# Starting the next image pair's first layer ahead of the second layer's attention: input in a different buffer, statistics in the warp, first taps in the gaps

## What was changed

The input of the next pair is loaded in the body into `xN`, the words of `h16` (L2's fp16 halves, free once L2's last offset convolution is done), not into `xP` after the attention. Its statistics (`gn0_stats`) are taken in VectorE's body, ahead of the last `l2_step`. In the head, the rest of `gn0` and ScalarE's normalisation come right after the key-value product of the attention; the buffer `S` that it fills is free by then because the denominators' spread `inv` has moved to the arena. Taps 0 to 4 of `l0_t8` are put between the steps of the attention and of L3's centres; taps 0 to 2 accumulate in `xN`, tap 3 moves the sum to `xP`, once the attention is through. The second denominators (`heads(v, 1)`) follow base blocks 0 and 1, where they preceded them. TensorE does L3's dots and norm groups 0 to 5 ahead of the attention proper, and one norm group after each of its later parts. The last full step is unrolled, as it loads no next pair. The diff, cut to its core:

```diff
--- before.py
+++ after.py
@@ -76,10 +76,10 @@
 PA_L1 = PA_TURNS + 2 * len(BLOCKS)
 PA_BASE = PA_L1 + NCH + KVR
 PA_DEN = PA_BASE + NCH * (4 + TURNS)
-DEN_USE = (PA_DEN - TURNS + 1, PA_DEN + 2)
+DEN_USE = (PA_DEN - TURNS + 1, PA_DEN + 6)
 NB = len(BLOCKS)
-PA_NUM = PA_DEN + 2
-PA_ATT = PA_NUM + 2 * NB
+NUM_USE = (PA_DEN + 1, PA_DEN + 3, PA_DEN + 6, PA_DEN + 8)
+PA_ATT = PA_DEN + 2 + 2 * NB
 ATT = [("num", 0), ("num", 1), ("proj", 0), ("num", 2), ("proj", 1), ("num", 3), ("proj", 2), ("proj", 3)]
 PA_USES = PA_ATT + 2 * len(ATT)
 PD_USES = 1 + 1 + 1 + 1 + 1 + 1
...
@@ -90,6 +90,7 @@
 VD_USES = 1 + 1 + 1 + 1 + 1 + 1 + 1 + 2 + 1 + 1 + 1 + 1
 T8_PE = 5
 T8_DVE = 25 - T8_PE
+MOVE_TAP = 3
 DVE_P_LINKS = 6 + T8_DVE
 DVE_V_LINKS = 462
 ACT_V_LINKS = 4
...
@@ -173,8 +174,6 @@
         hp = S[:, 0:L0H * L0W].rearrange("p (r c) -> p r c", c=L0W)
         heads_d = nc.dram_tensor("heads", (2, DROWS, CH), F32, kind="Internal").ap()
         s16 = S[:, :].bitcast(F16)
-        inv_f = S[:, 0:NCH * CH]
-        inv = inv_f.rearrange("p (c f) -> p c f", c=NCH)
         st = s16[:, 0:2 * SH * SW].rearrange("p (l r c) -> p l r c", l=2, c=SW)
         st_words = S[:, 0:SH * SW].rearrange("p (a r c) -> p a r c", a=2, c=SW // 2)
         t2f = sb("t2f", [P, T2H * T2W])
...
@@ -199,6 +198,7 @@
         hr = rc(hr_f[:, :], EW)
         h3 = hr_f[:, 0:N]
         h16 = sb("h16", [P, 2, H, W], F16)
+        xN = h16[:, :, :, :].bitcast(F32).rearrange("p l r c -> p (l r c)")
         off = sb("off", [P, 4, 2, SUB])
         x3 = off.rearrange("p a b f -> p (a b f)")
         av = sb("arena_v", [P, (4 * TAPS + 4) * SUB])
...
@@ -229,12 +223,21 @@
         umat = part(P, P)
         hsel = part(P, P)
         cbS = part(QPX, P)
+
+        inv_f = av[:, o[0]:o[0] + NCH * CH]
+        sim = part(QPX, NJ * NQ * S3)
+        pick = part(QPX, NJ * NQ * S3)
+        taken = part(QPX, NJ * NQ * 8)
+        top = part(QPX, NJ * NQ * 8)
+        hT3 = part(QPX, 2 * NQ * (P + 1)).rearrange("p (b q f) -> p b q f", b=2, q=NQ)
+        simT = part(P, NJ * QPX).rearrange("p (j f) -> p j f", j=NJ)
         hsm = part(P, P)
         hsT = part(P, P)
         ym = part(HC, P)
         tq = part(P, NQ * P).rearrange("p (q f) -> p q f", q=NQ)
         tt = part(P, P)
         ssr = part(P, 2)
+        inv = inv_f.rearrange("p (c f) -> p c f", c=NCH)
         assert o[0] <= (4 * TAPS + 4) * SUB, o[0]
         gmax = sb("gmax", [P, 2])
         gtop = sb("gtop", [1, 2])
...
@@ -350,10 +355,13 @@
                 if n == "qkv1_l":
                     sp.dma_start(su[n][C:P], a).then_inc(w_loaded.sem, 16)
 
-            def load(p):
-
-                sp.wait_ge(x2_ready.sem, x2_ready.at(p, 0))
-                sp.dma_start(xP[:, :], x_v[bass.ds(p, 1)].rearrange("a p f -> (a p) f")).then_inc(x_loaded.sem, 16)
+            def load(p, v=None):
+
+                if v is not None:
+                    sp.wait_ge(va.full.sem, va.full.at(v, NWIN * (2 * SUBR // OR) * 2))
+                else:
+                    sp.wait_ge(x_moved.sem, x_moved.at(p, 0))
+                sp.dma_start(xN, x_v[bass.ds(p, 1)].rearrange("a p f -> (a p) f")).then_inc(x_loaded.sem, 16)
 
             def heads(p, t):
 
...
@@ -376,21 +384,23 @@
                 sp.wait_ge(out_ready.sem, out_ready.at(u))
                 sp.dma_start(y_v[bass.ds(u, 1)].rearrange("a p f -> (a p) f"), x3).then_inc(stored.sem, 16)
 
-            def step(p, v, u):
+            def step(p, v, u, more=True):
                 if u is not None:
                     keep(u)
                 if v is not None:
                     heads(v, 0)
                     heads(v, 1)
-                if p is not None:
-                    load(p)
                 if u is not None:
                     store(u)
-
+                if p is not None and more:
+                    load(p + 1, v)
+
+            load(0)
             step(0, None, None)
             step(1, 0, None)
-            with sp.Fori(2, PAIRS) as s:
+            with sp.Fori(2, PAIRS - 1) as s:
                 step(s, s - 1, s - 2)
+            step(PAIRS - 1, PAIRS - 2, PAIRS - 3, more=False)
             step(None, PAIRS - 1, PAIRS - 2)
             step(None, None, PAIRS - 1)
             sp.wait_ge(stored.sem, stored.at(PAIRS, 0))
...
@@ -414,16 +424,19 @@
             for based in (pa.free, pd.free, va.free, vd.free, x2_ready, stored, kept):
                 pool.sem_inc(based.sem, based.base)
 
-            def border0(p, first=False):
-
-                if not first:
-                    pool.wait_ge(x2_ready.sem, x2_ready.at(p, 0))
+            def border0(p, v):
+
+                if v is not None:
+                    pool.wait_ge(kv_ready[1].sem, kv_ready[1].at(v))
                     settle(pool)
-                pool.memset(gram_f, 0.0)
                 pool.memset(hp[:, 0:L0R, :], 0.0)
                 pool.memset(hp[:, L0R + H:L0H, :], 0.0)
                 pool.memset(hp[:, L0R:L0R + H, 0:L0C], 0.0)
                 pool.memset(hp[:, L0R:L0R + H, L0C + W:L0W], 0.0).then_inc(hp_border.sem, 1)
+                if v is not None:
+                    pool.wait_ge(x2_ready.sem, x2_ready.at(v))
+                    settle(pool)
+                pool.memset(gram_f, 0.0).then_inc(gram_zero.sem, 1)
 
             def border1(p):
 
...
@@ -713,11 +729,11 @@
             def att_base(p, r):
 
                 tiles(p, r, [(kvm[:, 0, :], T2R, T2C, t2p)])
-                assert A.n == PA_NUM + 2 * (r + 1)
-
-            def l1_att(p):
-
-                for kind, r in ATT:
+                assert A.n == NUM_USE[r] + 2
+
+            def l1_att(p, between):
+
+                for k, (kind, r) in enumerate(ATT):
                     y0, n = BLOCKS[r]
                     if kind == "num":
                         tiles(p, r, [(kvm[:, 1, :], 0, 0, rc(qagg, W))])
...
@@ -725,7 +741,8 @@
                         pe.wait_ge(o_ready.sem, o_ready.at(p, NB + r + 1))
                         tiles(p, r, [(wt["proj_l"][:, 0, :], T2R, T2C, t2p),
                                      (wt["proj_l"][:, 1, :], -y0, 0, rc(o2[:, r % 2, 0:2 * n * W], W))])
-                assert (A.n, D.n) == (PA_USES, PD_USES), (A.n, D.n)
+                    between(k)
+                assert A.n == PA_USES, A.n
 
             def gn2(v):
                 VD.n = 0
...
@@ -904,26 +921,34 @@
             def head(p, v, u):
 
                 if v is not None:
+                    att_base(v, 0)
+                    att_base(v, 1)
+                if p is not None:
+                    gn0(p)
+                if v is not None:
                     heads(v, 1)
-                    for r in range(2):
-                        att_base(v, r)
                 if u is not None:
                     l3_centres(u)
                 if v is not None:
-                    for r in range(2, NB):
-                        att_base(v, r)
+                    att_base(v, 2)
+                    att_base(v, 3)
                 if u is not None:
                     l3_through(u)
-                if v is not None:
-                    l1_att(v)
-                if u is not None:
                     l3_dots(u)
-                    for g in range(4):
+                    for g in range(6):
                         l3_norm(u, g)
-                if p is not None:
-                    gn0(p)
-                if u is not None:
-                    for g in range(4, 2 * NJ + 1):
+
+                def between(k):
+                    if u is not None and k >= 1:
+                        l3_norm(u, 5 + k)
+
+                if v is not None:
+                    l1_att(v, between)
+                elif u is not None:
+                    for k in range(len(ATT)):
+                        between(k)
+                if u is not None:
+                    for g in range(5 + len(ATT), 2 * NJ + 1):
                         l3_norm(u, g)
                 rounds = l0_convs(p) if p is not None else None
                 if p is not None:
...
@@ -1025,12 +1051,12 @@
                 return fn(out, src, ACT.Identity, bias=mv[lo:hi, g, 7:8], scale=mv[lo:hi, g, 2:3])
 
             def gn0(p):
-                A.n = 0
                 std(0, p)
                 act.wait_ge(hp_border.sem, hp_border.at(p))
-                norm(hp[:, L0R:L0R + H, L0C:L0C + W], rc(xP[:, :], W), 0).then_inc(h_ready[0].sem, 1)
+                norm(hp[:, L0R:L0R + H, L0C:L0C + W], rc(xN, W), 0).then_inc(h_ready[0].sem, 1)
 
             def l0_convs(p):
+                A.n = 0
                 for y0, n in BLOCKS:
                     for half in range(2):
                         act.wait_ge(pa.full.sem, pa.full.at(p, A.n + 1))
...
@@ -1108,13 +1134,18 @@
                         .then_inc(pa.free.sem, 1)
 
             def heads(p, t):
+                A.n = DEN_USE[t] - 1
+                if t:
+                    act.wait_ge(pa.free.sem, pa.free.at(p, A.n))
                 act.wait_ge(pa.full.sem, pa.full.at(p, A.n + 1))
                 b = A.bank()
```

(142 more changed lines are left out.)

## What the kernel has to compute

```python
x = x + _L0_conv_ref(_gn(x), ...)   # and so for L1, L2, L3; _gn has 32 groups, two channels each
# L0: 7 shifted copies correlated with x (a small gram), a 1x3 and a 1x5 convolution,
#     and a depthwise 5x5 convolution with dilation 2
t8 = _conv(x, w8, (4, 4), dilation=(2, 2), groups=c)
t12 = t8 - (t10 - t7)
# L1: linear attention, 8 heads of 8, over qkv and over agg = 1x1(5x5 depthwise(qkv))
vk = jnp.einsum('bhdn,bhen->bhde', v, k)
out = jnp.einsum('bhde,bhen->bhdn', vk, q)
out = out[:, :, :-1] / (out[:, :, -1:] + ATT_EPS)
out = conv2d(out, w_proj)
# L2: 3x3 convolution gives two offsets for each pixel, then a bilinear warp of x
out = v_t + fx * (v_b - v_t)
# L3: clusters of cosine similarity: centres of each fold, norms of q, argmax, dispatch
cn = centers / jnp.clip(jnp.linalg.norm(centers, axis=-1, keepdims=True), eps)
xn = qf / jnp.clip(jnp.linalg.norm(qf, axis=-1, keepdims=True), eps)
```

## Where the time went without the edit

| what | value |
|---|---|
| median of 3 runs | 4280.06 us |
| the profiled execution's own time | 4290.62 us |
| its span | 4288.8 us |
| busy: TensorE (PE) | 3324.5 us, 78% |
| busy: VectorE (DVE) | 3110.9 us, 73% |
| busy: ScalarE (ACT) | 1538.7 us, 36% |
| mean granted TensorE clock | 0.847 of full |
| body of one full step, 1640 to 1832 us: PE / DVE busy | 186.45 / 177.08 us |
| head, 1832 to 1846 us: PE / DVE busy, clock | 9.04 / 8.10 us, 0.98 |
| head, 1846 to 1882 us | 17.90 / 15.88 us, 0.59 |
| head, 1882 to 1902 us | 14.77 / 16.69 us, 0.76 |
| head, 1902 to 1946 us | 40.55 / 23.48 us, 0.62 |
| head, 1946 to 1986 us | 31.45 / 38.93 us, 0.80 |
| DMA, 1840 to 1848, 1848 to 1856, 1872 to 1880 us: share | 0.32, 0.50, 0.69 |
| the base blocks' first multiplications (L1495) start | 1858.91 us |
| the last of them ends, attention's `heads` DMA is issued | 1869.49, 1869.57 us |

### Its profile

How to read it: one execution, slowest core, us unless ns; L and a number is a source line. 1 busy time by engine, 2 the same in 40 slices (tenths; PEclk the granted TensorE clock), 3 DMA queues, 4 the chain that set the end, 5 groups by cost and what they waited for, 6 DMA issues and landing times.

```text
span 4288.8 us, 98555 instructions
## 1 busy us (share of the span) xinstructions
PE 3324.5 (78%) x41448; PEld 2106.2 (49%) x41448; DVE 3110.9 (73%) x5290; ACT 1538.7 (36%) x2289; POOL 108.5 (3%) x285
## 2 busy tenths in 40 slices
PE   3699379978897888978898888968898788976107
PEld 1365136654455545645465545645465545644006
DVE  6601769857797768957797678957797687964992
ACT  1121145413552236413553235513543235514321
POOL 0000000000000000000000000000000000000000
PEclk9899689968998799977999699977999689977555
DMA  1000000010001000020001000020001100010000
GB/s 41 1 2 21 30 1 3 17 49 16 2 3 51 16 16 2 3 65 16 1 3 35 32 16 2 3 65 16 1 3 35 33 16 2 3 50 16 1 13 18
DMA packets 27084, 77.06 MB, mean 18 GB/s; under 512 B 5600, under 2 KB 23392, under 8 KB 23392
## 3 DMA queue, kind: packets, MB, share of 16 engines
q1 hardware_dynamic: 26592, 70.26, 5.2%
HBM read 41.34 MB, written 16.06 MB: 13 GB/s over the span
## 4 chain that ended last, share of the span: by engine, by line
PE 60%; DVE 25%; issue 7%; ACT 4%; DMA 2%; SPq 1%; DVEq 0%; POOL 0%; ACTq 0%; POOLq 0%
PE bank L649 19%; PE bank L666 10%; DVE xP L1403 8%; PE bank L530 7%; PE bank L747 5%; PE bank L790 3%; DVE arena_v L1592 3%; PE bank L800 3%; DVE arena_v L1584 2%; PE bank L708 2%; PE bank L559 2%; PE bank L619 1%; PE bank L887 1%; PE bank L626 1%; DVE t2f L1495 1%
## 5 line engine op out<-in xcount | busy, mean ns | idle before, releaser
L1584 DVE TENSOR_TENSOR arena_v<-arena_v,hr_f 128x392 f32<-128x392 f32 x1600 | 865.4, 561 | 68.4 <-ACT arena_v L1150 44.3
L649 PE MATMUL bank<-S,w_qk 64*128 64x448 f16 x8400 | 816.2, 351 | 3.6 <-ACT qa L1100 3.6
L1592 DVE TENSOR_TENSOR arena_v<-arena_v 128x392 f32<-128x392 f32 x1280 | 717.0, 560 | 3.3
L649 PEld LDWEIGHTS bank<-S,w_qk 64*128 64x128 f16 x8400 | 401.2, 93 | 404.0 <-issue 7.0
L1403 DVE SCALAR_TENSOR_TENSOR xP<-S,w_w_l,xP 128x3136 f32<-128x3136 f32 x160 | 557.4, 3484 | 32.8 <-ACT S L1025 24.5
L747 PE MATMUL bank<-h,w_off 64*128 64x385 f16 (+3 forms) x3456 | 344.3, 361 | 200.4 <-ACT off L1134 181.9
L666 PE MATMUL bank<-S,w_v 64*64 64x224 f16 x16800 | 420.5, 257 | 0.1
L666 PEld LDWEIGHTS bank<-S,w_v 64*64 64x64 f16 x16800 | 406.3, 106 | 20.6 <-issue 20.4
L1146 ACT ACTIVATE arena_v<-off,hatk 128x392 f32<-128x392 f32 x640 | 334.9, 612 | 89.1 <-DVEq L1667 88.5
L747 PEld LDWEIGHTS bank<-h,w_off 64*128 64x128 f16 x3456 | 187.7, 104 | 357.0 <-issue 191.6
L1134 ACT ACTIVATE off<-bank,w_div 64x392 f32<-64x392 f32 x256 | 149.2, 583 | 425.5 <-PE bank L747 422.1
(11 more groups left out here) (205 smaller groups left out, 3839.8 us busy)
## 6 DMA issues: line engine op xcount, KB each, us to landing
S<-heads SPq DMA_DIRECT2D x112, 224.0 KB, 3.9
xP<-in_x SPq DMA_DIRECT2D x8, 1568.0 KB, 6.8
off<-xV SPq DMA_DIRECT2D x8, 1568.0 KB, 7.4
out<-off SPq DMA_DIRECT2D x8, 1568.0 KB, 5.2
heads<-qa SPq DMA_DIRECT2D x16, 196.0 KB, 2.2
hr_f<-in_off_l SPq DMA_DIRECT2D x1, 1152.0 KB, 5.4
p<-in_p_l SPq DMA_DIRECT2D x2, 112.0 KB, 2.8
w_w_l<-in_w_l SPq DMA_DIRECT2D x1, 192.0 KB, 2.4
```

The lines of the kernel that those rows point to most:

```text
L649: last = mm(two[im], w_qk[ps, wl, t, :], st[ps, hl, RC * c + dy:RC * c + dy + RC, dx:dx + W], start=(t == 0 and n == 0), stop=(t == K5 * K ...
L1584: op((ky, kx, "m"), V.tensor_tensor(rc(out, W), rc(wx[:, kx, :], W), hr[:, r0 + ky:r0 + ky + SUBR, kx:kx + W], ALU.mult))
L1592: op((ky, kx), V.tensor_tensor(row, row, wtmps[:, kx % 2], ALU.add))
```

## Measured

Faster: a run takes 1.6% less time than it did.

| | before | after |
|---|---|---|
| median | 4282.55 us (4 runs, 4279.32 to 4291.06) | 4215.34 us (4 runs, 4203.14 to 4218.47) |
| ratio, 95% interval | | 0.9835 (0.981 to 0.986) |
| span of the profiled execution | 4288.8 us | 4211.3 us |
| mean granted TensorE clock | 0.847 | 0.868 |

A forecast was written before the change was run, and what follows sets the result against it. Body bound by TensorE (186 of 192 us), head by a chain through both engines and the DMA; full steps -5 us and step 1 12 to 17 us saved, about -18 us: 4262 us, range 4222 to 4302.

The forecast's parts named there:

- The step that failed: Head of a full step: second spread some 6 us later, TensorE at the norms about 1892 us, attention ending about 1930.
- the full-clock case: Head of a full step: VectorE takes the norms at about 1937 instead of 1945.5 us, 8.5 us won.
- the low-clock case: Head of a full step with TensorE at the lower clock: 1.5 us lost; six full steps +33 us with the body's cost.
- the cost in the body: Body of a full step: statistics, 3.79 us and a little, on VectorE with hardly any slack, add about 4 us.
- the six full steps: All full steps: -27 us, or +33 us at the lower clock; weighed at -5 us in all.
- the prediction's slower case (4298 us): Full steps: TensorE stays at the lower clock through dots, norms and attention; each loses 5.5 us, only step 1 gains.
- The statistics in the body: VectorE's body: statistics of 3.79 us and a little pass on to the end, about 4 us per full step.
- Step 1: Step without L3: load, statistics and norm between attention and first tap go, saving about 12 to 17 us.
- The taps in the gaps: Head of a full step: three taps, 10.5 us, delay base blocks and L3's centres; two taps follow the attention.

## Afterwards

### Why the prediction was right in direction and far too small

Forecast were 4262 us (-18 us), and 4215.34 were measured (-67 us). A full step is one with three pairs in flight; there are six. Times within a step are from the start of L3's row sums; L3's cosines, which need the norms, are the mark at which the head's gain is read.

- **The main cause of the 67 us is that two parallel chains behind the attention went at once.** TensorE's dots and norms (45 us) moved ahead of and into the attention, and VectorE's load, statistics, normalisation and three of five taps moved ahead of it. The attention ends 21 to 32 us later, but the cosines come 15 us after its end instead of 52 to 60. With the norms' order alone the kernel took 4343.63 us, slower than before (4285.66 in the same series): the cosines waited for VectorE's chain. With the next pair's input, statistics and taps ahead alone it took 4302.97 us, ratio 1.001: they waited for TensorE's tail. Each half alone wins nothing; together they win 67 us. The forecast had this mechanism; it missed its size.
- **The step that failed: the attention was to end at about 1930 us of the trace instead of 1901, 38 us after TensorE reached the norms, at the full clock, and 10 us later still at the low one.** In that time fall six norm groups and the attention with seven more between its parts. TensorE reached the norms as forecast, 50 us after the row sums (50.2 in a step at the full clock), but the attention ended 31.4 us later at the full clock and 39.6 at the low one. The six groups took about 11.5 us at the full clock (9 us by the prediction's own 3.0 us at half clock), which leaves 27 to 29 us for the attention, and that was too much. Its part on VectorE took 19.9 to 21.4 us in the full steps with the seven groups in it, as without (20.6 to 21.0). VectorE sets its pace, with under 2 us of waits in a part of 19.9 us, and TensorE, busy for all of a window of 22 us at a clock of 1.00, fits the groups in.
- **What this did to the sum.** In the full-clock case VectorE took up the norms about 15 us earlier in the step than before, not 8.5. In the low-clock case a loss of 1.5 us was expected; two full steps had 0.50 through dots and six norm groups, and still their cosines began 5 us earlier than before, as the clock rose when the attention began. So the cases were worth -15 and -5 us in the head, not -8.5 and +1.5, and the first full step, whose norms had been late before, -23. After the cost in the body the six full steps gave 54.7 us in the profiles where the forecast had weighed them at 5. In no full step did the low clock last through the attention, as the prediction's slower case (4298 us) wanted.
- **A part of the gain is the clock, and how large it is stays open.** In the kernel before, the tail of norms ran at 0.50 for most of its length in every full step (the four large multiplications of a norm group, L790, took 1.79 us, not 0.98). In the step from which the forecast was read, the clock fell right behind a wait of 2.72 us of TensorE for ScalarE, and then stayed at 0.50 though TensorE was busy for all of the next 20 us. With the input, statistics and taps ahead and the norms behind, one step had its norms at the full clock: its cosines began at 99 us, close to the 97 of the change, and at 117 in the other five. That suggests that the norms' new place gives above all that they do not stand behind the attention at the low clock. In the changed kernel's own steps the level is worth 9 of the 15 us (cosines at 97 and at 106 us). Which level a step got was not set by an experiment. For the kernel before, VectorE's idle 8.9 to 9.8 us is an estimate of the most that a full clock in its tail could have given, as VectorE's own chain binds behind it.
- The clock's levels are in the Trainium skill, "TensorE: Matmul & The Clock Gate", section "What's actually happening": 1.2 and 2.4 GHz. The trace agrees: windows without a change of level stand at 0.50 or 1.00.
- **The statistics in the body: priced at 4 us, cost 5.** About 3 us in the body and, in four of six full steps, 1.7 us behind it. With the statistics taken at the start of the head the kernel took 4178.13 us, since VectorE waits there for the first denominators; it was a cost that had no need to be on the path.
- **Step 1: 12 to 17 us expected, 14 us came, by luck** (the body began at 619.2 instead of 633.2 us). The forecast took off the load, statistics and normalisation between attention and first tap, and those 16 us did go; but the attention ended 11 us later even without taps in its gaps, which was not charged. With all taps behind the attention the body began at 630.2 us, 3 us earlier than before. The other 11 us come from the three taps in the gaps, which the sum for this step did not have. The body took 4 us back.
- **The last attention, which has no L0, was left out of the sum.** It saved 12.5 us: its copy had waited 23.81 us for TensorE and now waits 1.43. The norms' order alone gave 10.7 of them.
- **The taps in the gaps** were counted as a delay of the attention and as work saved, and so it is: with all five behind the attention the kernel took 4231.35 us, its attention 5 us earlier and its cosines 5 us later than with the change.

### What to carry to other kernels

Where two engines' chains end together behind a stage, price them as a pair: moving either alone is worth nothing or costs time, and one that is moved into the stage of the other engine may lengthen it by next to nothing (here 19.9 to 21.4 us with seven norm groups, 20.6 to 21.0 without). Before such work is given a length, ask which engine sets the pace of the host stage, and what clock TensorE will have in it: here groups that ran at half clock behind the attention ran at the full one between its parts. And a small piece that must move off a path belongs in a wait that the trace shows by name (here 6.3 us for the first denominators), not on an engine that is 92% busy.

### What had not been expected of the hardware

TensorE stayed at the lower of its two levels while the profile has it busy without a gap. With the next pair's input, statistics and taps ahead and the norms behind the attention, a window of 40 us (columns as for the windows above):

```profile
1418.00:1458.00 40.00, 40.00 (x168) 35.61 (x170) 5.08 (x3) 8.65 (x14) 0.00 (x0) 0.50 0.00 0
```

In another step of the same execution TensorE was busy 38.21 of 40 us at 0.87 with the same work, and its cosines came 18 us earlier. The ten executions of this kernel spread over 71 us, the fastest at a mean clock of 0.860 (4261.8 us), the longest at 0.845 (4332.93). The changed kernel's four spread over 15 us. Why one step got the full clock and the others did not is open.
